# GpSimd's add of y moved to the head of its step in the channel stage of a two-layer metaformer

## What was changed

The block that adds y to tile c+7 moves, unchanged, from behind the power and the shift of its step to the head of the step.

```diff
             def step(r, c, has):
+                if has(7):
+
+                    n = c + 7
+                    if n % PT < 2:
+                        b = 2 * (n // PT) + n % 2
+                        alone(pool, y_loaded[b % 4], 16 * IMG_TILES * (r + b // 4 + 1))
+                    pool.wait_ge(x1_loaded[n % 8], 16 * (4 * r + n // 8 + 1))
+                    x_rows = x_ring[:, n % PT, :].rearrange("p (r s) -> p r s", s=IMG_W)
+                    rows = slice(n % PT // 2 * TILE_ROWS, (n % PT // 2 + 1) * TILE_ROWS)
+                    y_rows = y_ring[:, n // PT % 2 * 2 + n % 2, :].rearrange("p (s r) -> p r s", r=IMG_H)[:, rows, :]
+                    pool.tensor_tensor(x_rows, x_rows, y_rows, ALU.add).then_inc(x2_ready, 1)
                 if has(-2) or has(5):
...
-                if has(7):
...
-                    pool.tensor_tensor(x_rows, x_rows, y_rows, ALU.add).then_inc(x2_ready, 1)
                 pair, m = pair_of(r, c)
```

## The program it belongs to

```python
t = t + _L0_ffn_ref(_ln_t(t), ...)        # y: the result of a recurrence over the tokens
x = _from_tokens(t, x)                    # x2 = x1 + y
x = x + _L1_conv_ref(_ln_c(x), kernel)    # x3 = x2 + blur(norm over channels of x2), 4x4 taps
t = _to_tokens(x)
t = t + _L1_ffn_ref(_ln_t(t), ...)        # gates, softmax over tokens, top 8 of each expert, small ffn
# _ln_c, _ln_t: (v - mean) / sqrt(var + eps) over the 128 channels of each token
```

## The kernel as it stood

| what | before |
|---|---|
| median of 3 runs | 5092.59 us |
| the profiled execution's own time | 5097.26 us |
| its span | 5095.6 us |
| mean granted TensorE clock, whole span | 0.915 of full speed |
| busy, whole span: TensorE, VectorE, GpSimd | 85%, 79%, 41% |
| adds of y between 3200 and 4400 us of the span | 212 |
| load of x1 into the ring, issue to landing, same stretch (median) | 4.2 us |

### Profiler output for the unedited kernel

The page is one execution under the profiler, slowest core; times in us unless marked ns, Lnnn a source line. Parts: engine busy times, 40 slices in busy tenths (PEclk is TensorE's granted clock), DMA queues, the critical chain, the costliest instruction groups (busy, mean ns, idle before and its releaser), DMA issues. The chain is left out here.

```text
span 5095.6 us, 77188 instructions
## 1 busy us (share of the span) xinstructions
PE 4345.3 (85%) x15937; PEld 2401.9 (47%) x15937; DVE 4018.8 (79%) x12720; ACT 1722.8 (34%) x3867; POOL 2082.0 (41%) x2516
## 2 busy tenths in 40 slices
PE   8999999999999999999997847777777777754777
PEld 4444444444444444444443315565565655622333
DVE  8998999999999999999987746778877787841444
ACT  2222222222222222222226735555555555620000
POOL 3333333333333333333320007777777777720000
PEclk9999999999999999999998978899998898967666
DMA  2333333333333333333349997777777786758999
GB/s 76 111 99 103 107 94 111 92 109 94 110 92 110 93 110 101 102 108 93 111 132 354 398 368 242 236 239 251 227 253 231 238 257 222 241 196 327 374 413 382
DMA packets 497497, 969.21 MB, mean 190 GB/s; under 512 B 111216, under 2 KB 117808, under 8 KB 484848
## 3 DMA queue, kind: packets, MB, share of 16 engines
q1 hardware_dynamic: 492528, 956.38, 56.3%
q0 software_dynamic: 4608, 9.58, 0.7%
HBM read 526.43 MB, written 439.35 MB: 190 GB/s over the span
## 5 line engine op out<-in xcount | busy, mean ns | idle before, releaser
L578 PE MATMUL psum<-basis,herm 128*128 128x512 f32 x4608 | 2148.2, 593 | 0.0
L578 PEld LDWEIGHTS psum<-basis,herm 128*128 128x128 f32 x4608 | 820.1, 191 | 738.4 <-issue 672.9
L734 DVE SCALAR_TENSOR_TENSOR basis<-z,basis 128x512 f32<-128x512 f32 x1792 | 1127.2, 675 | 0.0
L629 ACT ACTIVATE z<-psum 128x512 f32<-128x512 f32 x256 | 152.8, 597 | 1939.5 <-PE psum L564 1939.5
L657 POOL TENSOR_TENSOR rstd<-var_eps,minus_half 128x4 f32<-128x4 f32 x512 | 680.3, 1329 | 40.3
L655 POOL TENSOR_TENSOR var_eps<-moments,eps_t 128x4 f32<-128x4 f32 x256 | 140.9, 550 | 1340.9 <-DVE moments L712 952.0
L1082 PE MATMUL psum<-band,blur_in 128*128 128x320 f32 (+4 forms) x2944 | 655.5, 376 | 0.0
L1082 PEld LDWEIGHTS psum<-band,blur_in 128*128 128x128 f32 x2944 | 534.8, 206 | 111.1 <-issue 20.4
L1125 ACT ACTIVATE blur_in<-blur_in,shift_c,root 128x128 f32<-128x128 f32 x1024 | 421.3, 482 | 385.0 <-POOL shift_c L1194 384.8
L707 DVE BATCH_NORM_STATS2 sub_stats<-psum 128x6 f32<-128x128 f32 x2048 | 451.1, 281 | 3.3 <-PE psum L595 1.7
L1190 POOL TENSOR_TENSOR root<-var_sum,half 128x8 f32<-128x8 f32 (+1 forms) x263 | 424.4, 1614 | 1.7 <-POOL minus_c L1184 0.5
(11 more groups left out here) (140 smaller groups left out, 5281.5 us busy)
## 6 DMA issues: line engine op xcount, KB each, us to landing
chunk<-wx_dram SPq DMA_DIRECT2D x36, 2048.0 KB, 19.1
token_dram<-tokens SPq DMA_DIRECT2D x256, 260.0 KB, 5.0
x_in<-in_x_dram SPq DMA_DIRECT2D x256, 256.0 KB, 3.0
x_dram<-x SPq DMA_DIRECT2D x256, 256.0 KB, 2.0
rstd_rows<-rstd_dram SPq DMA_DIRECT2D x256, 256.0 KB, 3.4
wx_dram<-wx SPq DMA_DIRECT2D x32, 2048.0 KB, 6.6
y_dram<-chunk SPq DMA_DIRECT2D x32, 2048.0 KB, 18.6
x_ring<-x_dram SPq DMA_DIRECT2D x256, 256.0 KB, 4.2
```

Of the source, the lines that this page charges most:

```text
L578: mm = pe.matmul(p_conv[c % 2][:], herm[:, k, :], basis[:, c % 2, k, :], start=(k == 0), stop=(k == DEG))
L734: dve.scalar_tensor_tensor(basis[:, k, d, :], z2[:, k, :], float(CENTRE[d]), basis[:, k, d - 2, :], ALU.subtract, ALU.mult).then_inc(basis ...
```

## Measured

About level: a run takes 0.32% more time than it did.

The changed kernel takes 5109.97 us (median of 10 runs, 5105.05 to 5115.3), against 5092.98 us before in the same series: a ratio of 1.0032, 95% interval 1.0023 to 1.0042, which is 17 us slower. The profiled execution took 5108.56 us, its span is 5106.9 us, and the loss lies in the channel stage: from the first to the last of VectorE's 256 sums of the blur in it (L1310 in both kernels) it lasts 1424.7 us in place of 1405.0. The rest of the profiled execution took no longer than before.

What follows compares the result with a forecast made beforehand. No channel-stage engine is full; engines wait for each other in a loop, VectorE being fullest. VectorE's 75.1 us of waits in 1200 gave 91 us over 256 steps, less a fifth 72, so 5020 us, range 4960 to 5085.

Steps and rivals of the forecast that it cites:

- the step from a shorter wait to a shorter kernel: VectorE's waits for transpose (27.7 us) and blur (47.4), 75.1 us in 1200, counted as 91 us saved over 256 steps.
- a fifth off: Cut from the 91 us gain for adds at the head waiting oftener for their tile loads, leaving 72 us.
- how much of TensorE's wait goes: Channel stage: most of TensorE's 205.2 us at the transpose, waiting for GpSimd's add, should go, but not all counts.
- The change adds, removes and shortens nothing: Channel stage: the 1534 ns add only moves ahead of the wait for moments and the 1614 ns power.
- strongest way to slower: Late loads: the add holds up the power about 0.3 us a step, feeding itself, about 5170 us; chance of slower 0.10.

## Looking back

### Why the prediction was wrong

The prediction was 5020 us, a gain of 72; the kernel came out 17 us slower than before, at 5109.97.

The stage goes in 16 steps for each pair of images. In step 8 GpSimd issues a gather of the chosen rows, about 10 us, and at the end of step 12 it makes the power (reciprocal roots) that these rows need. From that, in step 13, VectorE makes the weights and ScalarE 8 weighted matrices, and TensorE then multiplies them with the rows in 16 products. The times below are means over 13 pairs, counted from the end of VectorE's sum of step 8.

**The main cause.** What VectorE gained behind the gather it waited away at the power of the chosen rows, and TensorE lost clock in the wait that followed. With the add at the head VectorE ended step 12 at 26.2 us in place of 29.2. But the power came at 33.8 us, hardly earlier than before (34.3), VectorE's product with it was held up by an add, and the weighted matrices began at 35.5 us, as before. TensorE stood 4.6 us for them in place of 2.4, and was then granted a mean clock of 0.54 of full speed in place of 0.94: the 16 products took 3.61 us in place of 2.18. Step 15 ended 1.6 us later than before, 16 times over, and 1.4 us of that are those products. With the add at the head only in the four steps behind the gather, where loads are waited for as little as before and the product of the weights is not held up, the kernel still took 5107.66 us, 0.24% over before.

**Why the power came no earlier.** From the end of the gather to the end of that power GpSimd took 19.3 us before and 19.2 after. Only 1.8 us of this had been a wait for moments (the means and variances that VectorE hands over), so moving the add could save no more. The move did end that wait, but GpSimd then stood 0.5 us for loads, and its own operations took 18.3 us in place of 17.0. The add had come to lie beside VectorE's masks (four operations of 128x1024 for each pair of images, in the selection of the top 8): 12 of 52 masks began inside an add and took 2.3 us in place of 1.2, and GpSimd's small sum behind the add then ended only with the mask, after 1.2 us in place of 0.2. Without this there would still have been little to win: in the three pairs in which no mask was held up the stretch took 18.5 to 18.8 us, and in the ten such pairs of the kernel before 18.5 to 19.2. A last run fits that, though a gain had been expected of it: with GpSimd's power of the chosen rows one step earlier, the changed kernel had its next shift (which ScalarE's norm needs ahead of the weighted matrices) 2.4 us later and lost another 0.25%, and the kernel before had it 0.2 us later and lost nothing.

**Wrong: the step from a shorter wait to a shorter kernel.** The prediction added up what VectorE waits for the transpose and the blur, 75.1 us in 1200, took it as time saved over the 256 steps, 91 us, and took a fifth off. 54.3 us of those waits did go. By the timeline 5.2 of 5.3 us of them in 16 steps lay in steps 9 to 11, right behind the gather, and VectorE's next hand-over from GpSimd lies in step 13. There it now waited 12.4 us for the power of the chosen rows, where it had waited for none, and 19.7 us more for the pooled sum, and two small products took 24.4 us longer: 56.5 us the other way. The mean over a stretch of 200 us, in which GpSimd is busy for 154, hid a part of each 16 steps in which GpSimd sets the pace.

**Too large: how much of TensorE's wait goes.** The prediction had most of it going. It fell from 205.2 to 120.6 us in the middle 1200 us. The prediction put the wait down to the power that stood in front of the add; the larger part, 8.1 us in each 16 steps, was for the first add behind the gather, and it is 8.3 us now.

**Missed: what the add now runs beside.** "The change adds, removes and shortens nothing" left what it lengthens at nothing. Besides the masks it is VectorE's small product with the power of the chosen rows: the add follows that power at once, and the product took 1231 ns in place of 156, until the add ended. With that one add of 16 put back behind the power the product took 173 ns and the kernel 5102.93 us, 0.10% over before in place of 0.32%, so this part of the loss is some 11 us. With that one add alone at the head the product took 628 ns and the kernel 5125.47 us, 0.59% over before.

**Too small in itself, but not what made the kernel slow: the loads.** A fifth was taken off for adds that wait for their loads. They waited 122.9 us in place of 26.3, but GpSimd's waits for moments fell by 139.5 us, and the steps 0 to 8, where most of the waiting is, took 38.8 us in place of 39.2. So the prediction's strongest way to slower, loads that hold up the power and feed on themselves, is not what the profile shows, though the outcome was on its side.

**Not settled.** With the add at the head in steps 14, 15 and 0 to 8 alone the median was 5112.72 us, 0.36% over before, and the runs lay between 5100.94 and 5123.25; what cost that was not found, and the loads may be part of it. Nor was a kernel run in which GpSimd's work behind the gather is shorter, or in which the adds keep clear of the masks, so whether the moved add then pays is not shown.

### What to carry to other kernels

A wait that shrinks is a gain only if the next hand-over behind it comes earlier too: before a wait is counted, place it in the period of the program, and look which engine has the work between it and that next hand-over. If that is the engine whose work is only reordered, it can give no more than the time it stood idle there (here 1.8 of 19.3 us). Ask of any piece of work that is moved what will now run beside it: an unchanged add cost VectorE some 1.1 us each time it came to lie on a two-input product. And a wait that grows in front of TensorE can cost something on top of its length: here 4.6 us of standing in place of 2.4 went with 1.4 us more for the next 16 products.

### What the runs showed of the hardware

A VectorE operation on two inputs in SBUF was held up by GpSimd's add of 128x512 for all the rest of that add: in 14 of 14 pairs in the middle of the stage the 128x8 product started 0.18 to 0.33 us into the add and ended within 0.03 us of its end, after 1.22 to 1.36 us in place of 0.16. The profile shows this as busy time, not as a wait. The Trainium skill has this on the page "SBUF — State Buffer", section "Who interferes with whom": a VectorE instruction with two SBUF inputs contends with a GpSimd instruction that reads SBUF, and the order of issue decides which of the two is blocked. The trace agrees for the add, both ways round: the masks that began inside an add ended 1.1 us after it, nearly the 1.22 us that a mask takes elsewhere, and GpSimd's small sum of 128x8, begun while such a mask ran, took 1.18 to 1.21 us and ended within 0.06 us of the mask's end. For the power the trace does not agree: in the kernel before the same product lay in the middle of GpSimd's 1.65 us power of 128x8, which also reads SBUF, in 14 of 14 pairs, and took 0.15 to 0.16 us.
